# Group attention: the last addition of the rotary embedding moved from VectorE to GpSimd

### What does this kernel compute?

```python
def _rope(x, pos):
    ...
    x1, x2 = jnp.split(x, 2, axis=-1)
    return jnp.concatenate([x1 * cos - x2 * sin, x1 * sin + x2 * cos], axis=-1)
...
h = _rmsnorm(hidden_states, ln1_w)
q = (h @ Wq).reshape(B, S, NH, HD)
k = (h @ Wk).reshape(B, S, KVH, HD)
v = (h @ Wv).reshape(B, S, KVH, HD)
q = _rope(q, pos)
k = _rope(k, pos)
k = jnp.repeat(k, rep, axis=2)
v = jnp.repeat(v, rep, axis=2)
scores = jnp.einsum('bqhd,bkhd->bhqk', q, k) / jnp.sqrt(jnp.float32(HD))
scores = jnp.where(causal[None, None], scores, jnp.float32(-1000000000.0))
attn = jax.nn.softmax(scores, axis=-1)
o = jnp.einsum('bhqk,bkhd->bqhd', attn, v).reshape(B, S, NH * HD) @ Wo
x = resid + o
```

### What was edited?

GpSimd adds each unit's two products, behind its sine product, and VectorE no longer does. The operands, their type and their shape are the same.

```diff
             def sine(i):
                 ...
                 pool.wait_ge(swap_done, 2 * i + 2)
                 pool.tensor_tensor(tokens(turned[:, i % 2, :]), tokens(turned[:, i % 2, :]), table(rope[1]),
                                    ALU.mult).then_inc(sin_done, 1)
+                grp, t, m = unit_of(i)
+                now = q[:, m, t * HT:(t + 1) * HT]
+                pool.wait_ge(sin_done, i + 1)
+                pool.wait_ge(cos_done, i + 1)
+                pool.tensor_tensor(now, now, turned[:, i % 2, :], ALU.add).then_inc(q_done, 1)
...
-            def put_q(i):
-                if not exists(i):
-                    return
-                grp, t, m = unit_of(i)
-                now = q[:, m, t * HT:(t + 1) * HT]
-                dve.wait_ge(sin_done, i + 1)
-                dve.wait_ge(cos_done, i + 1)
-                dve.tensor_tensor(now, now, turned[:, i % 2, :], ALU.add).then_inc(q_done, 1)
...
             for i in range(LEAD):
                 cosine(i)
-                put_q(i)
...
                 if n:
                     cosine(unit_b(n - 1))
-                    put_q(unit_b(n - 1))
                 if n + 1 < N:
                     for u in range(2):
                         scale_mask_max(n + 1, u)
                 cosine(unit_a(n))
-                put_q(unit_a(n))
```

### Where does the old version spend its time?

The page is one execution under the profiler, slowest core; times in us unless marked ns, Lnnn a source line. Parts: engine busy times, 40 slices in busy tenths (PEclk is TensorE's granted clock), DMA queues, the critical chain, the costliest instruction groups (busy, mean ns, idle before and its releaser), DMA issues. The chain is left out here.

```text
span 2345.7 us, 40605 instructions
## 1 busy us (share of the span) xinstructions
PE 2162.3 (92%) x14955; PEld 1570.9 (67%) x14955; DVE 1316.6 (56%) x2409; ACT 927.2 (40%) x1667; POOL 986.2 (42%) x852
## 2 busy tenths in 40 slices
PE   7989999788999998889999999698989999989998
PEld 7667877577888887533333333286767777769997
DVE  4754677638787878543333333587853666653333
ACT  1422322345454543236666665226542323232220
POOL 2524555446556664216666665355531111012220
PEclk9999999799999999989999999899999999989999
DMA  3011000221111210557666878620021001001110
GB/s 129 34 59 59 28 28 2 77 69 58 57 65 47 68 46 19 191 213 169 143 146 141 236 212 274 186 87 33 2 77 45 28 28 41 1 28 54 54 54 32
DMA packets 56927, 194.41 MB, mean 83 GB/s; under 512 B 8244, under 2 KB 8500, under 8 KB 49844
## 3 DMA queue, kind: packets, MB, share of 16 engines
q1 hardware_dynamic: 36676, 147.45, 18.2%
q0 software_dynamic: 17280, 38.94, 8.4%
q10 hardware_dynamic: 2784, 5.51, 0.6%
HBM read 158.71 MB, written 33.16 MB: 82 GB/s over the span
## 5 line engine op out<-in xcount | busy, mean ns | idle before, releaser
L2338 PE MATMUL bank<-m_ring,m_bT 128*64 x576 | 267.3, 607 | 3.6 <-ACT m_upper L2066 3.4
L2340 PE MATMUL bank<-m_upper,m_bT 128*64 128x512 f32 x576 | 267.3, 607 | 0.0
L2261 DVE SCALAR_TENSOR_TENSOR m_prod<-bank,m_slot_rows,m_silu 64x256 f32<-64x256 f32 x144 | 69.6, 483 | 276.8 <-ACT m_silu L2012 181.7
L2338 PEld LDWEIGHTS bank<-m_ring,m_bT 128*64 128x64 f32 x576 | 74.0, 138 | 143.1 <-issue 143.1
L1984 POOL DMA_INDIRECT m_sum<-m_yb,m_idx x72 | 103.3, 1435 | 131.2 <-DVE m_yb L2272 108.6
L1048 ACT ACTIVATE y_att_p_rows<-bank,y_att_n_top 112x375 f32<-112x375 f32 x128 | 71.6, 572 | 192.2 <-DVE y_att_n_top L1090 192.2
L2066 ACT ACTIVATE m_upper<-m_ring 128x1024 f32 x144 | 143.5, 1046 | 2.5 <-issue 2.2
L2366 PE MATMUL bank<-m_ring,m_aT 128*64 x288 | 137.0, 598 | 0.7 <-DVE m_aT L2278 0.7
L2368 PE MATMUL bank<-m_upper,m_aT 128*64 128x512 f32 x288 | 137.0, 598 | 0.0
L314 PE MATMUL bank<-f_hT_hi,f_w_hi 128*128 128x448 f32 x288 | 112.3, 390 | 14.4 <-DVE f_kT L531 3.2
L2552 POOL TENSOR_TENSOR z_w_lo<-z_raw,z_w_hi 128x1024 fp32r<-128x1024 f32 x21 | 50.4, 2398 | 158.2 <-ACT z_w_hi L2578 158.2
(11 more groups left out here) (473 smaller groups left out, 6210.8 us busy)
## 6 DMA issues: line engine op xcount, KB each, us to landing
m_ring<-in_m_w SPq DMA_DIRECT2D x32, 1536.0 KB
f_raw<-in_f_wq SPq DMA_DIRECT2D x64, 256.0 KB, 2.5
z_raw<-in_z_w SPq DMA_DIRECT2D x7, 1536.0 KB, 6.4
f_att_wo_raw<-in_f_wo SPq DMA_DIRECT2D x16, 512.0 KB, 4.1
m_sum<-m_slot_rows SPq DMA_DIRECT2D x4, 2048.0 KB, 17.5
x_c_raw<-in_ctxT SPq DMA_DIRECT2D x8, 752.0 KB, 10.3
y_c_raw<-in_ctxT SPq DMA_DIRECT2D x8, 752.0 KB, 9.6
a_raw<-in_a_wqk SPq DMA_DIRECT2D x8, 256.0 KB, 2.9
```

The source lines that it names most:

```text
L2338: pe.matmul(ps_gu[u % 2][0:HP, :], bT[:, n % 2, k, 0:HP], ring[:, bass.ds(slot + at, D)], start=(k == 0), stop=(k == KC - 1))
L2340: o = pe.matmul(ps_gu[u % 2][HP:P, :], bT[:, n % 2, k, HP:P], upper[:, n % 2, at:at + D], start=(k == 0), stop=(k == KC - 1))
```

### How long did it take before?

| | |
|---|---|
| time, median of 3 runs | 2348.89 us (2346.46 to 2355.25) |
| the profiled execution | 2347.45 us, span 2345.7 us, granted clock 0.962 |
| busy over the span | PE 92%, DVE 56%, POOL 42%, ACT 40% |
| the addition on VectorE, L1642 | 64 times, 624 to 1768 ns, median 859 |
| the sine product on GpSimd, L1521 | 64 times, 971 to 1847 ns, median 982 |
| 490 to 560 us: busy | PE 57.01, DVE 42.74, POOL 47.77 of 70 us; clock 0.95 |
| PE idle before the transposes, L1751, for the probabilities | 13.0 us, 10 times (490 to 910 us) |

### What happened to the run time?

New time over old: 1.007, so slower.

The changed kernel takes 2368.02 us (median of 4 runs, 2363.74 to 2370.81) against 2347.68 us for the kernel before in the same comparison (2342.16 to 2355.25): ratio 1.007, 95% interval 1.0047 to 1.0093. It is slower by some 16 us (2348.89 x 0.007), 11 to 22; the two medians are 20.3 us apart, a ratio of 1.009, which lies inside the interval.

What follows compares the result with a forecast made beforehand. TensorE was taken to set the pace in the steps. About 3.5 us from five steps and 5 us in the lead, less perhaps 2 us, gave +6.5 us: 2355 us, 2346 to 2366 in 8 of 10 cases.

Steps and rivals of the forecast that it cites:

- The bound: In the steps TensorE sets the pace, busy 98.67 of 100 us; VectorE, relieved of 64 additions, is not the bound.
- The lead, forecast at 5 us: In the lead GpSimd needs 3.3 us a unit, against 2.76: 0.55 us for each of some nine units.
- Five steps at 0.7 us, the others free, 3.5 us in all: Softmax probabilities end some 0.7 us later; five steps without output projection pay it, about 3.5 us; a projection hides it.
- About 2 us back from VectorE's shorter list: VectorE, without the additions, gives perhaps 2 us back where its products come late.
- The way to the other side: VectorE's free 1.67 us and less engine overlap shorten the softmax chain in waiting steps; time falls to about 2340 us.

### Why was the prediction wrong in size?

**The main cause.** The time was lost on GpSimd's list, in two places. One is the lead, in which twelve query units are made ahead of the 32 steps (one for each group of heads and sequence). There the addition makes GpSimd the slowest engine; with that part of the change alone the attention, from GpSimd's first sine product to the first operation of the mixture of experts, took 3.5 us more. The other is the steps: the five that have no output projection, and the steps beside them where the group of heads changes. With that part alone it took 10.9 us more, and with both 12.8 us (474.17 to 486.99 us), and the kernel 2368.02 us against 2347.68, ratio 1.007.

In a step without a projection two ways pass through GpSimd's list and are about equally long (times from the first weight load of the scores, second group). The first goes from the scores through the softmax to the transposes, which start at 9.06 us with the change and at 8.07 before, and on through TensorE's matmuls of a query unit, which need low weights from the same list, to the next scores. The second goes from the end of the list to VectorE's low parts of the output weights (what a rounded copy leaves over; done at 12.35 us before, at 13.39 with the change), behind which come the low parts of the probabilities and the next scores. The two additions push out both by about 1.0 us, and the step by 1.00 (14.46 to 15.46). In both kernels the first way is the longer one there, by 0.2 to 0.3 us: TensorE reaches the next scores 6.4 us after the transposes' start without standing idle. Shortening it uncovers the second: with both additions moved behind the softmax the transposes started at 5.92 us and the attention still took 490.56 us, with TensorE idle for VectorE ahead of the next scores. With one addition moved it took 484.63 or 487.91 us. So no place tried in the list avoided the loss; unit a's addition late together with an earlier load of the output weights was not tried.

Point by point:

- *The bound.* That TensorE sets the pace and VectorE's freed time buys nothing by itself was right: VectorE's busy time in 100 us of steps fell from 77.18 to 59.78 and behind the first four steps every step away from a change of group kept its length, mostly 14.08 us.
- *The lead, forecast at 5 us.* It was right in mechanism and nearly in size: 3.40 us a unit in place of 2.76, and the first scores 5.24 us late. The addition takes GpSimd 1.15 us, not the 0.97 that the sine product of the same shape suggested. The page "GPSIMD Engine Reference" of the Trainium skill, section "Engine selection", calls an elementwise operation with two inputs about 2 times slower on GpSimd than on VectorE; the traces come near it, 1.15 us against the 0.62 that VectorE's addition took undisturbed.
- *Five steps at 0.7 us, the others free, 3.5 us in all.* This is the step that failed. That the addition of unit a, behind VectorE's cosine product, holds up the subtraction of the maxima was right, but both halves of the term were too small. Of the five steps without a projection the two of the first group lost 2.06 and 2.01 us and the other three 0.99 to 1.16, not 0.7: the subtraction started at 5.4 and 5.6 us after the scores in place of 2.4 and 2.9 in the first two, and at 5.6 in place of 3.7 in the others, and VectorE's earlier maxima did not nearly cancel that. And the others were not all free. The sentence that a step with an output projection hides the delay, since TensorE came to the transposes 1.9 us after the probabilities were done, looked at one way only. The last projection of each old group lost 0.79 us at each of three changes of group, though its transposes started at 10.88 us in both kernels, because in that step VectorE makes half of the group's output weights behind GpSimd's list: they were done at 13.22 us in place of 12.43. The step after the one without a projection lost 0 to 0.74, with TensorE's clock: 0.95 over that step in the second group, where it lost 0.74, and 1.00 in the third, where it lost nothing. All this, less the 3.62 us of the lead's delay that the first step took up, comes to 7.6 us in place of 3.5, and to 10.9 where there is no delay from the lead.
- *About 2 us back from VectorE's shorter list.* Nothing shows it: in the kernel with the lead alone on GpSimd, where VectorE's list in the steps was as long as before, the first steps still gave 2 us back. They waited already, so they took up part of the lead's delay.
- *The number.* 2355 us was forecast with a range of 2346 to 2366, and within 0.5% as the likeliest case (0.73). The direction was right, the size under half: 2348.89 x 1.007 is 2365 us, at the range's upper end, and the median of 2368.02 lies 2 us above it. The case that came true, slower by over 0.5%, had 0.22.
- *The way to the other side,* a shorter softmax chain through an unburdened VectorE, did come about when the additions stood at the end of the list: 5.92 us from the scores to the transposes in place of 8.07. It won nothing, since the output weights then ended the wait.

The second of the two ways rests on a behaviour that the kernel before shows too. VectorE's two subtractions for the output weights read two tensors in SBUF, as GpSimd's operations do. They took 2.36 us with GpSimd idle for nearly all of it, 3.36 us in the kernel before, where GpSimd's list still ran for 1.1 us beside them, and 7.33 us beside a full list. In the kernel before they ran from 670.48 to 673.84 us, and GpSimd's list ended at 671.62 (670.35 + 1.27): 2.22 us before they were done. In the changed kernel, one step earlier, they ran from 665.24 to 669.23 us, and the list ended at 667.02 (665.72 + 1.30): 2.21 us again. In the second group's step without a projection they were done 2.21 to 2.25 us after the list had ended in eight of the ten kernels, however early they started, so what is put on the list ahead of that moment delays them. Where the list did not pause (with both additions of a step at the end of it and the output weights loaded earlier) they took their 7.33 us with GpSimd idle for 0.18 us of them, and held up its sine product and low weights by 0.76 and 0.97 us in turn. The page "SBUF — State Buffer" of the Trainium skill, section "Who interferes with whom", says that a VectorE instruction with two SBUF inputs contends with a GpSimd instruction that reads SBUF, and that the ports these two share are an exclusive lock; the traces agree, with 7.33 us against 2.36. By it, moving an addition between these two engines does not remove its cost on the shared ports where both are busy.

What stays open: why the clock in the step after a change of group was 0.95 in one group and 1.00 in another behind waits of nearly the same length. Nor is it shown what lowered the clock in the steps in which the kernel before lost 3.2 us when only the load of its output weights came earlier. The some 10 us by which the two profiled executions differ outside the attention (1871.5 and 1882.0 us) are not explained; nothing ties them to the change, since the changed kernel with one load moved took 1865.4 us there.

### What carries over to other kernels?

Before work goes from VectorE to GpSimd, look at every wait in the stretch that ends on GpSimd, and also at VectorE's long operations with two SBUF inputs: here they mostly ended 2.2 us into the next pause of GpSimd's list, and where it made no pause the two engines held each other up, so that list is on their path though no semaphore says so. Check the few steps that differ from the others (here the steps without an output projection and those beside a change of group) by themselves; an average over the steps, or one ordinary step, shows slack that they lack. A way that is shortened pays only up to the next one of nearly the same length: here 2 us won on the softmax bought nothing.

### What was not expected of the hardware?

VectorE and GpSimd hardly overlapped at all here where both read two tensors of SBUF: two subtractions of 128x1024 took 2.36 us alone and 7.33 us beside GpSimd, whose own operations went from 0.98 to 1.74 us and from 1.28 to 2.25.

GpSimd's time for one shape is not one number: 0.98 us for the product with a table that is repeated over the sequences, 1.15 us for the addition of two full tensors, both 128x448 in fp32. Whether the operation or the repeated operand makes the difference, no run separates.

An idle TensorE can be paid for again afterwards. Behind a wait of 2.5 us the granted clock was 0.51 for the next 6.7 us (its lower level of 1.2 GHz); the next scores follow these slow matmuls without a gap, so they are part of that step's length, and the following step runs at 1.00. In the third group of the same kernel, at a clock of 0.88 over the step in place of 0.77, it took 14.19 us in place of 14.46. In the changed kernel the wait is 2.83 us, and the step that follows still has 0.95. The windows of the kernel before, then of the changed one:

```profile
669.50:676.19 6.69, 6.40 (x20) 5.29 (x21) 5.71 (x9) 5.46 (x11) 3.86 (x5) 0.51 0.15 39
676.19:690.28 14.09, 14.09 (x79) 12.47 (x78) 9.79 (x20) 6.63 (x14) 6.86 (x8) 1.00 0.13 39
```

```profile
680.00:686.77 6.77, 5.92 (x20) 4.86 (x21) 4.81 (x9) 5.56 (x11) 2.91 (x3) 0.59 0.13 41
686.77:701.47 14.70, 14.70 (x80) 13.11 (x79) 8.29 (x18) 6.63 (x14) 9.90 (x11) 0.95 0.13 37
```

With both additions of a step at the end of GpSimd's list the idle time fell in one piece of 3.6 us right ahead of the scores, and the low clock fell on the output projection: 0.84 over a step of 16.59 us, 2.3 us longer than before (16.42 against 14.13 by the weight loads). But the price is not fixed: with unit a's addition alone at the end of the list TensorE stood idle for 2.49 us at the same place, and the step behind it ran at 1.00 and took 13.96 us. What decides between the two, these runs do not show.
